# Gathering the x rows of the seats: unrolled columns straight into place, or a loop through a slot

**Profiler page.** How to read it: one execution, slowest core, us unless ns; L and a number is a source line. 1 busy time by engine, 2 the same in 40 slices (tenths; PEclk the granted TensorE clock), 3 DMA queues, 4 the chain that set the end, 5 groups by cost and what they waited for, 6 DMA issues and landing times.

```text
span 9996.6 us, 60397 instructions
## 1 busy us (share of the span) xinstructions
PE 1604.8 (16%) x7434; PEld 1142.3 (11%) x7434; DVE 5529.0 (55%) x16671; ACT 594.1 (6%) x1219; POOL 6331.7 (63%) x6401
## 2 busy tenths in 40 slices
PE   5634232110344203520022100000000000000000
PEld 1223121110233102320011100000000000000000
DVE  6769475683999752446688755544455433332200
ACT  0011010000111101100000000000001000000000
POOL 6767665435577777767677576766422777665477
PEclk9855555555555555555555555555555555555555
DMA  0022121100233323333333221243211222432200
GB/s 10 17 74 94 46 79 42 38 28 0 92 119 120 107 75 79 95 81 91 85 101 101 63 49 45 47 39 40 30 34 46 46 44 43 40 40 31 26 19 21
DMA packets 588331, 568.95 MB, mean 57 GB/s; under 512 B 420141, under 2 KB 426210, under 8 KB 588177
## 3 DMA queue, kind: packets, MB, share of 16 engines
q0 software_dynamic: 192736, 160.49, 12.1%
q10 hardware_dynamic: 368192, 328.20, 9.9%
q1 hardware_dynamic: 27346, 79.76, 2.4%
HBM read 214.35 MB, written 357.06 MB: 57 GB/s over the span
## 4 chain that ended last, share of the span: by engine, by line
POOL 44%; issue 24%; DVE 19%; DMA 11%; POOLq 1%; DVEq 1%; PE 0%; SPq 0%; ACTq 0%; ACT 0%
POOL G L439 23%; POOL look L439 5%; DVE G L1706 5%; POOL X L439 4%; POOL pair L439 4%; POOL out L443 4%; POOL seatmap L443 4%; DMA G<-in_edge_attr,idxs 1%; DVE st L1219 1%; DMA G<-tab_d,idxs 1%; DMA alt_d<-G 1%; DMA G<-alt_d,idxs 1%; DMA tab_e<-rowsE 1%; DVE xm L1244 1%; DVE G L1955 1%
## 5 line engine op out<-in xcount | busy, mean ns | idle before, releaser
L439 POOL DMA_INDIRECT G<-tab_e,idxs x644 | 683.9, 1062 | 230.1 <-issue 189.3
L439 POOL DMA_INDIRECT G<-tab_d,idxs x616 | 640.3, 1039 | 221.0 <-issue 175.8
L439 POOL DMA_INDIRECT look<-flagtab,idxs x588 | 615.5, 1047 | 206.6 <-issue 170.1
L2067 DVE TENSOR_TENSOR G<-G,chn 128x896 f32<-128x896 f32 x76 | 83.1, 1093 | 951.2 <-DMA G<-tab_e,idxs 557.3
L439 POOL DMA_INDIRECT X<-in_x,dst_gat x392 | 421.4, 1075 | 255.2 <-issue 125.1
L439 POOL DMA_INDIRECT G<-alt_e,idxs x420 | 444.8, 1059 | 154.3 <-issue 127.6
L439 POOL DMA_INDIRECT G<-tab_c,idxs x392 | 441.7, 1127 | 143.0 <-issue 117.8
L439 POOL DMA_INDIRECT G<-tab_b,idxs x392 | 419.0, 1069 | 141.0 <-issue 111.0
L439 POOL DMA_INDIRECT pair<-lookup,idxs x392 | 417.9, 1066 | 140.3 <-issue 116.5
L940 PE MATMUL TR<-w4T,shared 128*128 128x64 f32 x2356 | 475.7, 394 | 190.4 <-ACT shared L719 190.4
L439 POOL DMA_INDIRECT G<-in_edge_attr,idxs x392 | 413.6, 1055 | 140.6 <-issue 129.7
(11 more groups left out here) (456 smaller groups left out, 7096.2 us busy)
## 6 DMA issues: line engine op xcount, KB each, us to landing
raw<-G ACTq DMA_DIRECT2D x84, 448.0 KB, 3.6
tab_d<-rowsD ACTq DMA_DIRECT2D x56, 469.0 KB, 2.6
tab_d<-G ACTq DMA_DIRECT2D x56, 469.0 KB, 2.8
xin<-in_x SPq DMA_DIRECT2D x56, 448.0 KB, 5.7
tab_a<-rowsA ACTq DMA_DIRECT2D x56, 448.0 KB, 2.5
tab_b<-rowsB ACTq DMA_DIRECT2D x56, 448.0 KB, 2.8
out<-shared ACTq DMA_DIRECT2D x56, 448.0 KB, 5.0
tab_c<-rowsC ACTq DMA_DIRECT2D x56, 448.0 KB, 2.5
```

The source lines that it names most:

```text
L439: pool.indirect_dma_start(to, None, table, bass.IndirectOffsetOnAxis(ap=index, axis=0), bounds_check=bound, oob_is_err=False).then_inc(s, 16)
L2067: v.tensor_tensor(g, g, wide(chn[:, 1, :]), ALU.mult).then_inc(dve_step, 1)
```

**Starting point.**

| what | value |
|---|---|
| time, median of 3 (lowest to highest) | 10002.47 us (9998.22 to 10004.95) |
| the profiled execution: its time, its span | 9998.24 us, 9996.6 us |
| busy GpSimd (POOL), VectorE (DVE), TensorE (PE) | 6331.7, 5529.0, 1604.8 us |
| share of the chain of waits: POOL, issue, DVE, DMA | 44%, 24%, 19%, 11% |
| first x gather starts, last x gather starts | 2548.0, 3129.64 us |
| stage_a on VectorE begins | 3421.5 us |

**Task.**

```python
edge_index = jnp.stack([src, dst])
h = jnp.maximum(_layernorm(x, axis=-1), 0.0)
x = x + _L0_gnn_ref(h, edge_index, W3, b3, W4, b4)         # two normalised convolutions
h = jnp.maximum(_layernorm(x, axis=-1), 0.0)
x = x + _L1_gnn_ref(h, edge_index, edge_attr, W, b, eps)   # relu(x[src] + edge_attr), summed by dst
h = jnp.maximum(_layernorm(x, axis=-1), 0.0)
x = x + _L2_gnn_ref(h, attn_w, temp, src, dst)             # 8 attention steps
h = jnp.maximum(_layernorm(x, axis=-1), 0.0)
x = x + _L3_gnn_ref(h, src, dst)                           # 10 propagation steps
```

**Change tried.** The x rows are gathered by a loop over chunks. GpSimd copies the chunk's 14 column indices into a small tile, gathers seven columns into one half of the slot G[:, 1], seven into the other, and copies each half, once landed, into X. A half of one chunk is copied out before the same half of the next is gathered, while the other half is under way. VectorE waits for one signal that X is in place and for the first-seat gather, which now goes first.

```diff
--- before.py
+++ after.py
@@ -243,7 +243,9 @@
         widest_stored = sem("widest_stored")
         widest_loaded = sem("widest_loaded")
         order_ready = sem("order_ready")
-        x_gathered = sem("x_gathered")
+        x_gathered = [sem("x_gathered0"), sem("x_gathered1")]
+        x_front = sem("x_front")
+        x_in_place = sem("x_in_place")
         gathered = [sem("gathered0"), sem("gathered1")]
         gathered3 = [sem("gathered3_0"), sem("gathered3_1")]
         used = [sem("used0"), sem("used1")]
@@ -536,15 +538,51 @@
 
             pool.wait_ge(order_ready, 1)
             last_row(x)
-            for j in range(COLS):
-                gather(X[:, j, :], x, dst_gat[:, j:j + 1], x_gathered)
-                if j % (2 * CH) == 2 * CH - 1:
-                    pool.wait_ge(x_gathered, 16 * (j + 1))
-            gather(X[:, FC, :], x, fidx[:, F_DST:F_DST + 1], x_gathered)
+            gather(X[:, FC, :], x, fidx[:, F_DST:F_DST + 1], x_front)
+            half = CH // 2
+            r_xg = [Reached(pool, f"pool_xg{h}") for h in (0, 1)]
+
+            def x_indices(c, s):
+                pool.tensor_copy(idxs[:, s, :], cols(dst_gat, c)).then_inc(pool_step, 1)
+
+            def x_gathers(s, h):
+                pool.wait_ge(pool_step, r_step.more(1))
+                pool.sem_inc(pool_waited, 1)
+                for j in range(h * half, h * half + half):
+                    gather(G[:, 1, j, 0:D], x, idxs[:, s, j:j + 1], x_gathered[h])
+
+            def x_rows(c, h):
+                pool.wait_ge(x_gathered[h], r_xg[h].more(16 * half))
+                pool.sem_inc(pool_waited, 1)
+                return pool.tensor_copy(X[:, ds(c * CH + h * half, half), :],
+                                        G[:, 1, h * half:h * half + half, 0:D])
+
+            def x_chunk(c, s):
+                x_rows(c - 1, 0)
+                x_indices(c, s)
+                x_gathers(s, 0)
+                x_rows(c - 1, 1).then_inc(pool_step, 1)
+                x_gathers(s, 1)
+
+            x_indices(0, 0)
+            x_gathers(0, 0)
+            x_indices(1, 1)
+            x_gathers(0, 1)
+            x_rows(0, 0).then_inc(pool_step, 1)
+            x_gathers(1, 0)
+            x_rows(0, 1).then_inc(pool_step, 1)
+            x_gathers(1, 1)
+            with pool.Fori(1, NCH // 2) as i:
+                x_chunk(2 * i, 0)
+                x_chunk(2 * i + 1, 1)
+            x_rows(NCH - 1, 0)
+            x_rows(NCH - 1, 1).then_inc(pool_step, 1)
+            pool.wait_ge(pool_step, r_step.more(1))
+            pool.sem_inc(pool_waited, 1)
+            pool.sem_inc(x_in_place, 1)
 
             r_ag = [Reached(pool, f"pool_ag{h}") for h in (0, 1)]
             r_as = [Reached(pool, f"pool_as{h}") for h in (0, 1)]
-            half = CH // 2
 
             def attr_rows(c, first):
                 pool.tensor_copy(idxs[:, 0, :], cols(eidx, c)).then_inc(pool_step, 1)
@@ -1670,7 +1708,8 @@
             v.tensor_copy(WI[:, :], WB[0:1, :]).then_inc(dve_step, 1)
             dve.wait_ge(dve_step, nth())
 
-            dve.wait_ge(x_gathered, 16 * (COLS + 1))
+            dve.wait_ge(x_in_place, 1)
+            dve.wait_ge(x_front, 16)
             with dve.Fori(0, NCH) as c:
                 fresh()
                 v.tensor_copy(chn[:, 0, :], dinv[:, ds(c * CH, CH)]).then_inc(dve_step, 1)
```

**Outcome.** Change in run time: +0.58%.

The changed kernel took 10058.46 us (median of 8 runs, 10054.49 to 10060.71) against 10001.05 us before (8 runs): a ratio of 1.0058, 95% interval 1.0047 to 1.0069. It is slower by 57 us. The profiled execution took 10064.05 us, its span is 10062.4 us.

The account below looks back on a forecast made before the run. GpSimd was taken to set the pace where the change acts, with VectorE idle 118.72 us before the sweep. Added work of +100 us less 41 removed gave +59 us, passed on whole: 10060 us, range 10028 to 10092.

Parts of the forecast that it names:

- Who sets the pace: Stretch of x gathers, edge attributes and sweep start: GpSimd sets the pace; VectorE sat idle 118.72 us before the sweep.
- Passed on whole: From the x rows to the kernel's end: every microsecond GpSimd gains or loses, up to about 118, arrives; +59 us.
- The row copies: x stretch, GpSimd: 56 added copies of 448 values per partition, 0.85 us each beside the dense work, 48 us in all.
- The copies of indices: x loop, GpSimd: 28 added copies with a longer wait of the gather behind each, 28 x 1.1 = 31 us.
- the waits for the second halves: x loop, GpSimd: 28 more waits of that kind, for the second half of each chunk, 17 us.
- The waits for landings: x gathers: 33.4 us of waiting every 28 columns goes; halves land while the other half is issued.
- the last half: End of the x gathers: the last half must land and be copied as well, 4 us.
- The step that failed: x gathers: 421.4 us busy and 392 gaps of 0.30 us, about 117, stay; the rest of issue, about 8, goes.
- 8 us of issue time: x gathers: the rest of the 125.1 us of issue beyond 392 gaps of 0.30 us, about 8, goes.
- The removal: x gathers: 33.4 us of landing waits and about 8 us of issue go, -41 us in all.
- The rival: x stretch: row copies 0.5 us, index copies 0.2, gathers 1010 ns: about +6 us, 10008 us; chance within 0.2%: 0.08.

**Why the prediction held in its direction and size.**

**The main cause.** The changed kernel is 57 us slower because GpSimd moves every x row a second time, in the instruction stream that sets the pace. 56 copies of 448 values per partition cost 45.6 us and the 28 gaps behind the ones that hold up a gather about 14 us (28 x 0.81 less 0.30). With the copies and those gaps left out and the loop kept, the x stretch (from the first gather of x rows to the first of edge attributes) took 582.2 us, as before the change (584.2) and 62 less than after it (644.6); the whole kernel then took 10040.55 us against 10032.75 for the kernel before on the same chip, no difference shown. With 56 such copies added to the kernel before, for nothing, it became 61 us slower.

**Who sets the pace.** The prediction said that GpSimd bounds this stretch, since VectorE sat idle for 118.72 us ahead of the sweep. That held: the idle time grew to 164.30 us in the changed kernel. With the kernel before changed in its landing waits alone, so that each lags one chunk of 14 columns behind, GpSimd got faster, the idle time shrank to 77.50 us and the whole kernel gained 42 us (9990.41 for 10032.75).

**Passed on whole.** The prediction let the loss reach the end of the kernel whole. This missed by a little. The x stretch grew by 60.4 us, but the edge-attribute stretch behind it shrank by 6.2. Its copies of indices took 8.2 us for 11.3 and the idle time ahead of its stores was 46.1 us for 49.1; its gathers took nearly the same, 412.9 us for 413.6. From the sweep on, the two kernels differ by 1.7 us.

**The row copies.** The prediction took 0.85 us for one, 48 us in all, from a GpSimd write of 392 values in 449 ns and from what a small copy lost beside the dense work. Measured: 815 ns, 45.6 us. There are two levels: 36 of the 56 took about 0.57 us, one 0.77, and 19 took 1.23 to 1.51. All 19 began inside an instruction of VectorE with two inputs in SBUF, or within 0.02 us of its start, and ended 0.41 us after it. The Trainium skill, SBUF — State Buffer, section SBUF: two separate sides, states that GpSimd and VectorE share a pair of ports, which one of them holds for a whole instruction where VectorE has two SBUF inputs and the GpSimd operation reads SBUF, or where VectorE runs in a two-port mode. The trace agrees with that in its two levels, and in what VectorE was doing at each of the long copies. VectorE would be the other one to lose: its stage_a began 19.8 us later, of which 13.3 were there before the stretch began. The 6.5 us that are left lie within its idle time.

**The copies of indices and the waits for the second halves.** For 28 copies of indices, with the wait behind each, the prediction took 31 us, and 17 us for 28 more such waits (28 of 0.58 us make 16). Measured: 12.2 us of copies and about 14 of gaps for the first, 26 in all, and 14 for the second.

**The waits for landings.** The prediction let 33.4 us go and nothing come back within the stretch, as one half lands while the other is issued. That held: 1.1 us of landing waits is left, at the end, where 4 us were allowed for the last half. The kernel before, with waits that lag one chunk behind as the only change, gained even 42: about 8 more than those 33.4, most of it in gathers that took 6.1 us less.

**The step that failed: what stays and what goes in the gathers themselves.** The prediction kept the gathers' 421.4 us unchanged, and let 8 us of issue time go that the gaps of 0.30 us didn't explain. Both were wrong. The gathers took 428.1 us (a mean of 1092 ns for 1075). And the stalls stayed: three before, 10.9 us in all, and five after, 10.3 us. Three of these five come at the same places as the three before, 112 or 113 gathers apart, and the sweep of tab_a, a loop in both kernels, shows them 112 apart as well, at about 2.2 us each. So they don't belong to the unrolled code; what makes them isn't shown. The removal was worth about 33 us, not 41, and 7 us came on top. With smaller terms elsewhere (26 for 31, 14 for 17, 46 for 48, 2 for 4) the sum of the stretch is 61 us where 59 was said: errors of 2 to 8 us cancelled, so that the time came out within 2 us of the 10060 that were said is in part luck.

The 7 us of longer gathers can be placed. What the gathers took above 1.005 us, the middle one's time, comes to 28 us before and 34 us after, and all but 1 us of it lies in gathers that began inside an instruction of VectorE with two inputs in SBUF. 39 gathers over 1.2 us began so before, 49 after. With the row copies left out there were 47 (a mean of 1088 ns), with the lagged waits 33 (1059 ns). So the copies are not the cause: each of these kernels issues its gathers in another rhythm against VectorE's work. That the rhythm alone makes the difference is not shown by a run.

**The rival.** The prediction named one way not to be slower: row copies of 0.5 us, index copies of 0.2 and gathers at 1010 ns, as in the table sweep, would bring the time to 10008 us. It failed on all three beside the dense work: 0.815 us, 0.437 us and 1092 ns.

**What to carry to other kernels.**

Where GpSimd issues the gathers that set the pace, a copy on GpSimd is paid in full: here 0.81 us for 448 values per partition, and about 0.5 us more for the hand-over where a gather waits for it. A landing wait of a straight gather can be taken off by letting the wait lag one chunk behind (542.2 us for 584.2 in this stretch, 9990.41 us for 10032.75 in the whole kernel); a staging slot is not needed for it. When such a change is priced, the gathers that stay are to be given one or two per cent either way too: 421.4 us became 428.1 in the changed kernel and 415.3 with the lagged waits, nearly all of it in gathers that began inside a two-input instruction of VectorE.

**What the runs showed of the hardware that was not expected.**

- A gather's time depends on what VectorE is doing when it begins. In the x stretch of all five kernels together, a gather that began inside an instruction with two inputs in SBUF, with 0.35 to 1.05 us of it to go, took over 1.2 us in 241 of 241 cases, and ended 0.87 to 0.91 us after that instruction. Inside an equally long reduction of one input it took 1.00 to 1.03 us (75 of 75), and so inside an addition with one of its two inputs in PSUM (12 of 12).
- A gather issued right behind a GpSimd copy without a wait starts after 0.17 us, where a wait makes it 0.81 and two gathers stand 0.30 apart. In the kernel with idle copies half of the gain was lost again: 28 of 56 such gathers met a two-input instruction and took 1.68 us.
- In the x stretch and in the sweep of tab_a, GpSimd stalls every 112 or 113 gathers, in all five kernels: 1.7 to 4.3 us in the x stretch, about 2.2 in the sweep.
- The kernel before took 32 us more on the second chip (10001.05 and 10032.75 us). The three kernels run there have 19 to 25 us of that behind the first sweep's start.
